# Selection inside the feed-forward, a centred residual with its sum in a 65th column, and one written-out pipeline for second norm and phases

## The diff under test

- **Selection.** The candidates are spread over the partitions by eight TensorE matmuls with a pattern that GpSimd makes at the start (`candidate`), not through DRAM. The eight digits are counted at places of the first five feed-forward steps, with a short chain on VectorE and a bf16 counting matmul. The places among equals are counted by accumulating matmuls in step 5, and VectorE makes `weigh`, the router weight or 0.
- **Feed-forward.** Gelu takes 1024 elements at a time. The sums are turned by a matmul with `cmat`, which subtracts the mean over the 64 features and puts their sum in a 65th column. ScalarE copies them out unscaled.
- **Residual.** `res` has 65 columns: the centred residual and its sum. The recurrence's output steps store `xc + nrm` and the sum instead of `cur + nrm`; the second norm has no mean of its own. `mean_back` adds the mean to the residual after the third norm's centring, once for each sequence.
- **Second norm and phases.** Loops are written out as one order for each engine. The first norm begins in the last feed-forward steps, inputs are held in two buffers (`xc2`), both halves of a phase matmul have banks of their own, and rounding handles a whole sequence, two behind.
- **Tables.** ScalarE loads the Gelu table ahead of the recurrence's last norms and the sine table without a wait for the last rounding.

The core of the diff; longer removed parts are the ones printed above:

```diff
-        res = sb("res", [P, NT, D])
-        yw = sb("yw", [P, NT, D])
+        res = sb("res", [P, NT, D + 1])
...
+                mean_of(dve, link, r, total[:, b0:b0 + 2, j])
             elif o == 70:
-                centre(dve, r, done)
+                centre(dve, r, done, total[:, b0:b0 + 2, j])
...
-                dve.tensor_tensor(own, r.cur[:, :, :], r.nrm[:, :, :], ALU.add)
+                dve.tensor_tensor(own, r.xc[:, :, :], r.nrm[:, :, :], ALU.add)
...
+            for t in range(TT):
+                link(pool.tensor_copy(candidate[:, t, :, :], eye[0:NT, t:NT:TT].unsqueeze(2).to_broadcast([NT, B, P // B])))
...
-            with pool.Fori(0, B) as n:
-                norm_rstd(pool, n)
+            def second_rstd(b):
+                pool.wait_ge(s_var, b + 1)
+                link(pool.tensor_scalar(stat[:, 3, :], stat[:, 2, :], EPS, None, ALU.add))
+                pool.tensor_tensor(stat[:, 4, :], stat[:, 3, :], nhalf[:, :], ALU.pow).then_inc(s_rstd, 1)
+            for b in range(B):
+                second_rstd(b)
...
+            def ff_gelu(b, m):
+                act.wait_ge(s_ff, 2 * b + m + 1)
+                if b >= 2:
+                    act.wait_ge(s_y, b - 1)
+                act.activation((gel, gp)[b % 2][:, :, m, :], banks[m][:, :].rearrange("p (h t) -> p h t", h=2),
+                               ACT.Gelu_apprx_tanh, bias=column(FF_B1 + m), scale=unscale[S_FF1]).then_inc(s_g, 1)
+            def ff_sum(b):
+                act.wait_ge(s_y, b + 1)
+                if b:
+                    act.wait_ge(s_yt, b)
                 act.activation(yt[:, :], bank[4][:, :], ACT.Identity, bias=column(FF_B2)).then_inc(s_yc, 1)
...
+            def ff_kept(b):
+                act.wait_ge(s_yt, b + 1)
+                act.activation(yw[:, b * TT:(b + 1) * TT, :].rearrange("p (h i) d -> p i h d", h=2), turned_sums,
+                               ACT.Copy).then_inc(s_ytr, 1)
+            def second_square(b):
+                act.wait_ge(s_xc, b + 1)
+                if b:
+                    act.wait_ge(s_var, b)
+                act.activation(sq[:, :, :], xc2[:, b % 2, :, 0:D], ACT.Square, scale=D ** -0.5).then_inc(s_sq, 1)
+            def second_high(b):
+                norm_high(act, b, b)
+            def second_copy(b):
+                norm_copy(act, xt[:, b * T:(b + 1) * T], bank[5], b)
+            def phase_gelu(b):
+                for half in range(2):
+                    act.wait_ge(s_kq, b * 2 + half + 1)
+                    if b:
+                        act.wait_ge(s_ph, b * 2 + half - 1)
+                    act.activation(gel[:, half, 0, :], bank[half][:, :], ACT.Gelu, bias=column(KQ_B1),
+                                   scale=unscale[S_KQ1]).then_inc(s_kqg, 1)
+            def phase_values(b):
+                act.wait_ge(s_v, b + 1)
+                act.activation(vv[:, span(b), :], tokens(bank[4][:, :]), ACT.Identity,
+                               scale=unscale[S_V]).then_inc(s_vr, 1)
+            def phase_tanh(b):
+                for half in range(2):
+                    act.wait_ge(s_ph, b * 2 + half + 1)
+                    if b:
+                        act.wait_ge(s_thr_r, b)
+                    act.activation(th[:, half, :], bank[2 + half][:, :], ACT.Tanh, bias=column(KQ_B2)).then_inc(s_th, 1)
+            ff_gelu(0, 0)
+            ff_gelu(0, 1)
+            for b in range(B - 2):
+                ff_gelu(b + 1, 0)
+                ff_sum(b)
+                ff_gelu(b + 1, 1)
+                ff_kept(b)
+            second_square(0)
+            ff_gelu(B - 1, 0)
+            second_square(1)
+            ff_sum(B - 2)
+            second_high(0)
+            ff_gelu(B - 1, 1)
+            ff_kept(B - 2)
+            ff_sum(B - 1)
+            second_square(2)
+            second_copy(0)
+            ff_kept(B - 1)
+            second_high(1)
             table(ACT.Gelu)
...
+            for b in range(B):
+                if 1 < b < B - 1:
+                    second_square(b + 1)
+                if b:
+                    phase_gelu(b - 1)
+                    if b > 1:
+                        second_high(b)
+                    phase_values(b - 1)
+                    phase_tanh(b - 1)
+                    second_copy(b)
+            phase_gelu(B - 1)
+            phase_values(B - 1)
+            phase_tanh(B - 1)
...
+            def ff_hidden(b, m):
+                if b:
+                    pe.wait_ge(s_g, 2 * b + m - 1)
+                for half in range(2):
+                    mm = on_norm(banks[m][:, half * 512:half * 512 + 512], W_FF1 + m * P, P, b, half)
+                mm.then_inc(s_ff, 1)
+            def ff_second(b, m):
+                if b and m == 0:
+                    pe.wait_ge(s_yc, b)
+                pe.wait_ge(s_g, 2 * b + m + 1)
+                for half in range(2):
+                    mm = pe.matmul(bank[4][half * D:(half + 1) * D, :], ffw2[:, m, :], (gel, gp)[b % 2][:, half, m, :],
+                                   start=(m == 0), stop=(m == KH - 1), skip_group_check=True)
+                if m == KH - 1:
+                    mm.then_inc(s_y, 1)
+            def ff_turned(b):
+                pe.wait_ge(s_yc, b + 1)
+                if b:
+                    pe.wait_ge(s_ytr, b)
+                else:
+                    pe.wait_ge(s_kept, 1)
                 for i in range(4):
-                    mm = pe.transpose(bank[5][:, i * P:(i + 1) * P], yt[:, i * P:(i + 1) * P], eye[:, :])
+                    mm = pe.matmul(banks[3][:, i * 256:i * 256 + 2 * (D + 1)], yt[:, i * P:(i + 1) * P], cmat[:, :],
+                                   start=True, stop=True, skip_group_check=True)
                 mm.then_inc(s_yt, 1)
-                if s > 0:
-                    count_digit(b - 1)
             def count_digit(i):
                 pe.wait_ge(s_enough, i + 1)
...
+                pe.matmul(bank[5][:, 0:1], groupb[:, :], enough, start=True, stop=True,
+                          skip_group_check=True).then_inc(s_digit, 1)
+            def spread_threshold():
+                pe.wait_ge(s_thr, 1)
+                pe.matmul(bank[5][:, 8:8 + B], ones32[:, :], thr8, start=True, stop=True,
+                          skip_group_check=True).then_inc(s_thr_all, 1)
+            def count_places():
+                own = bank[5][:, 128:192].rearrange("p (b t) -> p b t", t=TT)
+                pe.wait_ge(s_above, 1)
+                pe.matmul(bank[5][:, 128:192], trixb[:, :], equal, start=True, stop=False, skip_group_check=True)
+                for s in range(1, TT):
+                    pe.matmul(own[:, :, s:TT], ones[:, :], by_seq(equal)[:, :, 0:TT - s], start=False, stop=False,
+                              skip_group_check=True)
+                for t in range(TT):
+                    mm = pe.matmul(own, ones[:, :], by_seq(above)[:, :, t:t + 1].to_broadcast([P, B, TT]), start=False,
+                                   stop=(t == TT - 1), skip_group_check=True)
+                mm.then_inc(s_rank8, 1)
+            def second_turn(b):
+                norm_turn(pe, bank[5], b)
+            def kq_hidden(b):
                 pe.wait_ge(s_xt, OPEN + b + 1)
                 for half in range(2):
...
+                    if b:
+                        pe.wait_ge(s_kqg, b * 2 + half - 1)
+                    on_norm(bank[half][:, :], W_KQ1, P, b, half).then_inc(s_kq, 1)
+            def kq_values(b):
+                if b:
+                    pe.wait_ge(s_vr, b)
+                on_norm_tokens(bank[4], W_V, D, b, B_V).then_inc(s_v, 1)
+            def kq_second(b):
+                for half in range(2):
+                    pe.wait_ge(s_kqg, b * 2 + half + 1)
+                    if b:
+                        pe.wait_ge(s_th, b * 2 + half - 1)
+                    pe.matmul(bank[2 + half][:, :], wkq2[:, :], gel[:, half, 0, :], start=True, stop=True).then_inc(s_ph, 1)
+            ff_hidden(0, 0)
+            pe.wait_ge(s_wtc, 1)
+            for t in range(TT):
+                mm = pe.matmul(banks[3][:, t * P:(t + 1) * P],
+                               candidate[:, t, :, :].rearrange("p b c -> p (b c)"), wt[0:NT, :], start=True,
+                               stop=True, skip_group_check=True)
+            mm.then_inc(s_wall, 1)
+            ff_hidden(0, 1)
+            begun, begun_second, summed, prepared = range(4)
+            digits = {(0, begun): 0, (0, prepared): 1, (1, begun_second): 2, (2, begun): 3, (2, prepared): 4,
+                      (3, begun_second): 5, (4, begun): 6, (4, prepared): 7}
+            def digit_at(b, place):
+                if (b, place) in digits:
+                    count_digit(digits[b, place])
+            for b in range(B):
+                if b < B - 1:
+                    ff_hidden(b + 1, 0)
+                digit_at(b, begun)
+                if b == 5:
+                    count_places()
+                ff_second(b, 0)
+                digit_at(b, begun_second)
```

(151 more changed lines are left out.)

237 lines of the change are left out of this document (55 added, 182 removed).

## What the kernel has to compute

```python
# after the token features and the recurrence: x is (8, 1024, 64)
x = x + layernorm(x)                     # "done", written tile by tile
weights = norm_x @ wr + br               # router, (8, 1024)
_, idx = top_k(weights, 512); sel_idx = idx[:, :511]
h = gelu(norm_x[sel] @ w1 + b1)          # hidden 256
y = (h @ w2 + b2) * weights[sel]
x = x + scatter(y)                       # 0 where a token is not selected
# second norm, then the phases of keys and queries
n = layernorm(x); x = x + n
key_phase = tanh(gelu(n @ Wk1 + bk1) @ Wk2 + bk2) * freq * pi    # the same for the queries
V = n @ Wv + bv
...                                      # attention from phases, third norm, experts
```

## The kernel as it stood

| what | value |
|---|---|
| time, median of 3 runs | 1269.85 us (1269.3 to 1270.29) |
| the profiled execution | 1271.37 us, span 1269.6 us |
| PE (TensorE) busy | 1165.8 us, 92% |
| DVE (VectorE) busy | 724.8 us, 57% |
| ACT (ScalarE) busy | 812.8 us, 64% |
| mean granted TensorE clock | 0.634 |
| L663, the recurrence's matmuls, share of the chain that ended last | 41% |

### One profiled run, no edit

The page is one execution under the profiler, slowest core; times in us unless marked ns, Lnnn a source line. Parts: engine busy times, 40 slices in busy tenths (PEclk is TensorE's granted clock), DMA queues, the critical chain, the costliest instruction groups (busy, mean ns, idle before and its releaser), DMA issues.

```text
span 1269.6 us, 63563 instructions
## 1 busy us (share of the span) xinstructions
PE 1165.8 (92%) x27015; PEld 957.8 (75%) x27015; DVE 724.8 (57%) x3291; ACT 812.8 (64%) x4662; POOL 127.9 (10%) x217
## 2 busy tenths in 40 slices
PE   3799999999999999999999999969367799899998
PEld 2699999999999999999999999963223488333332
DVE  7555455555555555555555444444678466778774
ACT  1466677777777777777777766647255777465654
POOL 4200000000000000000000000010011023111010
PEclk9555555555555555555555555559666799899999
DMA  4000000000000000000000000000000000000000
GB/s 136 8 8 9 13 9 9 9 12 9 8 13 9 9 9 13 9 9 8 5 5 4 5 4 4 5 2 19 0 1 0 1 1 2 1 9 17 10 18 17
DMA packets 20898, 13.87 MB, mean 11 GB/s; under 512 B 11202, under 2 KB 19915, under 8 KB 20620
## 3 DMA queue, kind: packets, MB, share of 16 engines
q1 hardware_dynamic: 20620, 9.88, 2.9%
HBM read 7.74 MB, written 2.13 MB: 8 GB/s over the span
## 4 chain that ended last, share of the span: by engine, by line
PE 78%; issue 12%; DVE 5%; ACT 3%; POOL 2%; SPq 0%; DMA 0%; POOLq 0%; DVEq 0%; ACTq 0%
PE bank L663 41%; PE bank L759 7%; PE bank L1556 4%; PE bank L742 4%; PE bank L1336 4%; PE bank L445 4%; PE bank L538 3%; PE bank L1541 2%; PE bank L737 2%; PE bank L1450 1%; PE bank L754 1%; PE bank L399 1%; DVE gp L1938 1%; PE bank L462 1%; ACT space L1162 1%
## 5 line engine op out<-in xcount | busy, mean ns | idle before, releaser
L663 PE MATMUL bank<-space,whh_hi 128*128 128x8 f16 x16384 | 611.9, 169 | 11.2 <-DVE space L790 4.9
L663 PEld LDWEIGHTS bank<-space,whh_hi 128*128 128x128 f16 x16384 | 530.4, 105 | 34.4 <-DVE space L790 9.0
L790 DVE TENSOR_TENSOR space<-h_f,space 128x16 f16<-128x16 f32 x2048 | 288.8, 175 | 397.4 <-ACT h_f L771 392.4
L771 ACT ACTIVATE h_f<-bank 128x16 f32<-128x16 f32 x2048 | 299.2, 183 | 244.8 <-PE bank L663 237.3
L777 ACT ACTIVATE space<-bank 128x16 f16<-128x16 f32 x2048 | 298.0, 183 | 1.3 <-PE bank L663 1.3
L759 PE MATMUL bank<-space,wih_hi 128*128 128x32 f16 x2048 | 178.3, 188 | 0.0
L663 PE MATMUL bank<-space,whh_lo 128*128 128x32 f16 (+1 forms) x2096 | 145.2, 190 | 0.0
L742 PE MATMUL bank<-xr,wih_lo 128*128 128x32 f16 x512 | 123.3, 241 | 0.0
L1216 ACT ACTIVATE gel<-bank,ebias 128x512 f32<-128x512 f32 x128 | 81.0, 684 | 58.3 <-PE bank L1336 58.3
L445 PE MATMUL bank<-onehot,tab 128*128 128x128 f16 x448 | 116.8, 266 | 0.0
L759 PEld LDWEIGHTS bank<-space,wih_hi 128*128 128x128 f16 x2048 | 114.2, 104 | 0.2 <-issue 0.2
(11 more groups left out here) (286 smaller groups left out, 1631.3 us busy)
## 6 DMA issues: line engine op xcount, KB each, us to landing
space<-in_x SPq DMA_DIRECT2D x28, 129.0 KB, 3.2
out<-res SPq DMA_DIRECT2D x8, 256.0 KB, 2.6
space<-in_wrec SPq DMA_DIRECT2D x1, 768.0 KB, 4.1
space<-in_wx SPq DMA_DIRECT2D x1, 740.5 KB, 9.1
space<-router_dram SPq DMA_DIRECT2D x8, 64.0 KB, 2.4
brec<-in_brec SPq DMA_DIRECT2D x1, 260.0 KB
ew<-in_ew SPq DMA_DIRECT2D x1, 256.0 KB, 3.8
sel<-in_sel SPq DMA_DIRECT2D x1, 256.0 KB, 3.6
```

The costliest lines, as they stand in the source:

```text
L663: mm = pe.matmul(own[:, m, :], w[:, k, m * P:(m + 1) * P], steps(h, k), start=False, stop=False, skip_group_check=True)
L771: act.activation(h_f[layer][:, s % 2, :, :], own, ACT.Tanh, scale=scale[layer]).then_inc(s_h[layer], 1)
L790: dve.tensor_tensor(h[layer][:, :, s % RINGS[layer], 1, :], h_f[layer][:, s % 2, :, :], h[layer][:, :, s % RINGS[layer], 0, :], ALU.subtra ...
```

## Measured

Run time went down by 3.1%.

The changed kernel takes 1230.18 us (median of 4 executions, 1228.91 to 1231.81) against 1269.78 us: ratio 0.9689, 95% interval 0.9672 to 0.9706. It is 39.6 us faster, where 28.6 us was forecast. For the kernel before, slice 32 of the page shows 7 tenths for TensorE, not 8.

A forecast was written before the change was run, and what follows sets the result against it. The recurrence, most of the span, keeps its work; the stretch behind it is bound by dependent steps, with no engine full. 10.5 + 19.6 - 1.5 = 28.6 us gained, so 1241 us, range 1230 to 1253.

The forecast's parts named there:

- VectorE is left with 6.4 us, and a sequence takes 7.5 us.: Phases of the eight sequences: four VectorE instructions fewer each, about 7.5 us a sequence instead of 10.3, gaining 19.6 us.
- ScalarE and TensorE no longer wait for each other within one half: Phases: second reason given, beside the removed VectorE instructions, for a sequence of 7.5 us; no size of its own.
- If the granted clock stays low, a sequence takes 8.7 us.: Phases: if TensorE's granted clock stays low through the stretch, the gain there is 11 us instead of 19.6.
- The first phase matmul starts near 909 us, 10.5 us sooner.: Behind the recurrence: selection and first norm move inside the feed-forward, which ends near 907 us instead of 897.6.
- The 0.45 us for the turning matmul: Feed-forward: turning sums by full fp32 matmul instead of a transpose adds 0.45 us a step, 3.6 us for eight.
- the strongest way to a slower kernel: Recurrence: sum column and GpSimd's extra copies lengthen it, 4% of some 800 us, about 1273 us; slower given 0.03.
- The mean's return: Behind the phases: the mean is added back later on VectorE, beside a fuller TensorE, losing 1 to 2 us.

## Review

### Why the prediction was right on the direction and short by 11 us

**The main cause.** The phases of the eight sequences went from 10.3 to 6.1 us each, 29.5 of the 39.6 us. In the kernel before, VectorE's round, its instructions for one sequence, was the limit: 8.1 us busy, about 1 us in waits within the round for ScalarE's square and GpSimd's root, since the norm of one sequence ran from input to output before the next began, and the rest in gaps between instructions. The change took 1.7 us of instructions out, and took the input of the next sequence ahead of the output of this one, so that square and root run while VectorE works. In the steady part it then runs without a gap, 5.92 us a sequence. With the four instructions put back alone, a sequence of the steady part took 7.9 us and the kernel 1237.8 us. With the norm's order back alone, it took 8.7 us and the kernel 1250.1 us. With both back it took 8.8 to 8.95 us and the kernel 1251.4 us: the two hide in each other. So instructions and order together are 3.0 us a sequence. About 1.1 us more came from what that run kept: 0.45 us is the rounding, joined from two halves into one, and about 0.6 us are shorter gaps between VectorE's instructions, read from the rows, most of it ahead of four instructions that took an address from the loop. The last 0.2 to 0.3 us went with TensorE's clock.

**"VectorE is left with 6.4 us, and a sequence takes 7.5 us."** This is the step that failed in size, and in part in its reason. The 6.4 us missed that rounding 1024 elements at once takes 0.81 and 1.22 us where two halves took 2.48 us together, and the 7.5 us kept 1.1 us of waits on top. Subtracting from a busy total leaves the waits in; the diff's order showed that both waits would be covered. Seven sequences gave 29.5 us where 19.6 us was forecast, 9.9 of the 11.0 us missing. The reason given for the gain beside the four instructions was that ScalarE and TensorE no longer wait for each other within one half. That is not what shortened the steady sequences: with instructions and order of VectorE undone and the separate banks kept, the 1.1 us that stayed gained is made up by rounding and gaps on VectorE. What did it, VectorE's own waits and the order that covers them, the prediction did not name.

**Luck in the range.** The measured 1230.18 us lies 0.2 us inside the lower end of the forecast range (1230 to 1253 us), and two of the four executions lie below it (1228.91 and 1229.65 us). That the time lies in the range at all is luck.

**"If the granted clock stays low, a sequence takes 8.7 us."** It didn't stay low. The granted clock was 1.00 (2.4 GHz) from 922 to 942 us, where the kernel before had 0.67, a mean over its two levels. From 902 to 922 us the kernel before had 0.50 (1.2 GHz), with TensorE busy 4.95 of the 20 us; the changed kernel had 1.00, with 15.12 us. The clock stayed up because the idle stretch was gone; it was not what shortened the sequences. With dummy matmuls in the kernel before, the clock was 1.00 and the sequence still 10.0 us; the kernel gained 4.4 us, while executions of the kernel before beside it lay 5.6 us apart. In the new kernel the clock is probably still a condition of the 5.92 us: TensorE is busy 13.6 of 20 us there, and at half speed, by an estimate from that row, the same work would need some 27 us. A run of it at the low clock wasn't tried. The Trainium skill, "TensorE: Matmul & The Clock Gate", section "What's actually happening", says that the half clock is the default and activity releases it; the dummy matmuls, which raised 0.66 to 1.00 from 922 to 990 us, agree.

**"The first phase matmul starts near 909 us, 10.5 us sooner."** It started at 911.1 us, 8.3 us sooner, and in that are 4.4 us by which the recurrence ended later. Behind the recurrence the gain was 12.7 us. With the norm held back to the end of the feed-forward, the first phase matmul came 9.6 us later, counted from the recurrence's end: that part is the norm's latency, now covered. Selection inside the feed-forward gives 3.1 us net, since it lengthens the feed-forward: with the norm held back, that ran 58.2 us from the end of the recurrence to its last turned sum, against 51.6 us before. The feed-forward was forecast to end 9.4 us later and the first phase matmul 2 us behind it; it ended 8.9 us later, counted in the same way, and 0.3 us lay behind it. The 0.45 us for the turning matmul were about right, 1.16 us against 0.66 us.

**The recurrence.** The prediction said that it keeps its work, and named GpSimd's extra copies as the strongest way to a slower kernel, but put none of their cost into the sum. The recurrence ended 4.4 us later. The copies, 3.3 us of work, stood ahead of GpSimd's first root in the recurrence, VectorE waited 6.6 us for it instead of 3.1, and every later step shifted. With the copies 100 us later the recurrence ended 5.2 us sooner than in the changed kernel, and 4.0 to 5.6 us sooner than in all traces with the copies in front; 3.2 us of this are there at once, why more builds up is open. The new sum column costs nothing that shows.

**What was not in the sum.** The last sequence, from its phases to the first sine, became 3.7 us shorter (11.75 to 8.06 us, from the start of ScalarE's copy of its turned norm). In the kernel before with dummy matmuls it took 9.3 us, so 2.4 us of these go with the clock. The other 1.2 us are where the banks of their own do show: in that run both halves share one bank, and the first phase matmuls of the second half started 2.3 us behind those of the first (991.94 and 989.60 us); in the changed kernel those of both halves take 1.04 us together. That is read from the rows, and no run tries it alone. The mean's return and what else is behind cost 1.6 us, as forecast (1 to 2); no run separates them.

By terms: 28.6 us, less 2.2 at the start, plus 9.9 in the phases, plus 3.7 in the last sequence, less 0.1 behind, is 39.9 us, against 39.6 by the times and 39.8 by the spans.

### What to carry to other kernels

Where one engine's instructions are close to the length of a round, list its waits inside the round and ask of the new order which of them stays uncovered; a busy total minus the removed instructions is the new length only if none does. Two ways to shorten a round that each help alone may hide in each other, so undo them together before adding them up. Setup work that is put on an idle helper engine goes behind the first result that others wait for: 3.3 us of copies at the wrong place cost the whole kernel about 4 us.

### What the runs showed of the hardware

I had taken GpSimd's root over 128x8 elements at one length. It took 1.66 us where VectorE was idle, in the run with the norm's serial order. Timeline of the changed kernel, VectorE and GpSimd:

```profile
903.17 0.70 DVE L1804 TENSOR_TENSOR xc<-tmp,res 128x520 f32<-128x520 f32 x1
...
903.33 2.06 POOL L974 TENSOR_TENSOR stat<-stat,nhalf 128x8 f32<-128x8 f32 x1
```

Issued 0.16 us into a VectorE addition of two SBUF operands, it ended at 905.39 us, 1.52 us behind the end of that addition (903.87). In the run with the serial order it was issued 0.15 us into a subtraction of 1.23 us and took 2.60 us, and again its end, 923.45, is 1.52 us behind that instruction's, 921.93. The Trainium skill, "SBUF — State Buffer", section "Who interferes with whom", states that a VectorE instruction with two SBUF inputs contends with a GpSimd instruction that reads SBUF; both rows agree. So does a third: with the mean's four instructions put back, a root issued at 931.46 us, 0.30 us into a multiplication of two SBUF operands, took 1.94 us and ended at 933.40 us, again 1.52 us behind that instruction's end (931.88). By these rows what counts is the instruction under way when the root is issued: in the kernel before, a root at 955.57 us took 1.64 us although a subtraction of two SBUF operands began at 956.22 us, within it. Beside instructions with one input the rows don't settle it: 1.64 us in the kernel before beside one of 0.55 us, but 2.03 us beside one of 0.81 us with both parts undone, where the root's end (940.40 us) is 1.52 us behind that instruction's (938.88 us). A root of 2.6 instead of 2.06 us is a fifth of what the serial order cost, and its return to 2.03 us is part of why the four instructions more hardly made that run longer.
